# Recommender on one core: gathers by sample, grams of the next tile inside all layers, layer 4 inside the next layer 1

## The diff under test

The indices are laid out so that one gather fetches 128 successive pairs (sample, feature), and a bank of four gathers holds all features of 19 or 20 samples; a bank is copied to `zt` in up to three pieces. The grams of those samples follow their bank. For the tiles 1 to 3 both have places in all layers of the tile before. Layer 4 of a tile, and the turn ahead of it, lie inside layer 1 of the next. The loads of w3 and of the biases wait for the first tile's last gathers, and w3 is split during layer 2 of the first tile. The logits are transposed to four rows of 128, one sigmoid covers all, and one store of four rows replaces four stores of 128 single numbers.

```diff
-Z_GROUPS = [(f, min(ZG, N_CAT - f)) for f in range(0, N_CAT, ZG)]
-RING = 38
+GATHERS = TILES * N_CAT
+Z_BANKS = [(n, min(ZG, N_CAT - n)) for n in range(0, N_CAT, ZG)]
+SAMPLES = [(n + k) * P // N_CAT for n, k in Z_BANKS]
+READY = [0] + [m // Q for m in SAMPLES]
+RING = 40
...
-FEATURES_1 = [{1: [0], 3: [1], 6: [2]}, {0: [0], 1: [1], 4: [2]}, {0: [0], 1: [1], 3: [2], 7: [3]}, {}]
-FEATURES_2 = [{10: [3], 32: [4]}, {4: [3], 26: [4], 46: [5]}, {18: [4], 42: [5]}, {}]
-FEATURES_3 = [{4: [5], 16: [6]}, {10: [6]}, {2: [6]}, {}]
-TURN_2 = PRODUCTS_2 // 2 + 6
+STEPS = {
+    2: [("t", 0)], 5: [("g", 0)], 6: [("t", 1)], AT_2 + 4: [("g", 1)], AT_2 + 10: [("t", 2)], AT_2 + 18: [("g", 2)],
+    AT_2 + 27: [("t", 3)], AT_2 + 36: [("g", 3)], AT_2 + 42: [("t", 4)], AT_3 + 2: [("g", 4)], AT_3 + 5: [("t", 5)],
+    AT_3 + 10: [("t", 6)], AT_3 + 13: [("g", 5)], AT_3 + 15: [("g", 6)],
+}
+TURN_3, LAYER_4 = 0, 3
+TURN_2 = (PRODUCTS_2 // 2 + 6, 6)
+SPLIT_3 = (10, 20, 34, 44)
...
+        def bank_pieces(n):
+            b = n % NB
+            at, end = Z_BANKS[b][0] * P, (Z_BANKS[b][0] + Z_BANKS[b][1]) * P
+            first, last = -(-at // N_CAT), end // N_CAT
+            samples = zt[:].rearrange("p g q f -> p (g q) f")
+            bank = ft[:, n % 2, :]
+            pieces = [(samples[:, first:last, 0:N_CAT], bank[:, first * N_CAT - at:last * N_CAT - at].rearrange("p (s f) -> p s f", f=N_CAT))]
+            if at % N_CAT:
+                pieces.append((samples[:, first - 1, at % N_CAT:N_CAT], bank[:, 0:N_CAT - at % N_CAT]))
+            if end % N_CAT:
+                pieces.append((samples[:, last, 0:end % N_CAT], bank[:, last * N_CAT - at:end - at]))
+            return pieces
...
+            sp.wait_ge(gathered[0][NB - 1], 16 * Z_BANKS[NB - 1][1])
+            sp.dma_start(bc[:], bass.AP(tensor=rows_in.tensor, ...)).then_inc(rows_sem, 16)
-            for n in range(M1, SPLIT_LOADS):
-                sp.wait_ge(w1_in[2] if n < M1 + 2 else w_in[n - 2], 16)
+            for n in range(M1, SPLITS):
+                if n >= M1 + 1:
+                    at_least(sp, rows_sem if n == M1 + 1 else w_in[n - 2], 16)
                 load_to_split(n)
...
-            for t in range(TILES):
-                sp.wait_ge(probs_ready, t + 1)
-                sp.dma_start(out[t * P:(t + 1) * P, :], probs[:, t:t + 1]).then_inc(out_done, 16)
+            sp.wait_ge(probs_ready, 1)
+            sp.dma_start(out.rearrange("(t p) o -> t (p o)", p=P), probs[:]).then_inc(out_done, 16)
...
+            for n in range(GATHERS):
+                t, f = divmod(n, N_CAT)
+                if n >= RING:
+                    before, was = divmod(n - RING, N_CAT)
+                    pool.wait_ge(ft_ready, NB * before + was // ZG + 1)
+                pool.indirect_dma_start(
+                    out=rows[:, n % RING, :], out_offset=None, in_=emb.rearrange("c v e -> (c v) e"),
+                    in_offset=bass.IndirectOffsetOnAxis(ap=row_of[:, n:n + 1].bitcast(U32), axis=0),
+                ).then_inc(gathered[t % 2][f // ZG], 16)
...
+            def grams(t, b):
+                n = NB * t + b
+                if b == 0:
+                    pe.wait_ge(zt_dense, t + 1)
+                    at_least(pe, xb_ready, 2 * t)
+                pe.wait_ge(zt_dve if n % 2 else zt_act, n // 2 + 1)
+                if b > 0:
+                    pe.wait_ge(zt_act if n % 2 else zt_dve, (n - 1) // 2 + 1)
+                for g in range(READY[b], READY[b + 1]):
+                    r, k = divmod(g, HALF_G)
+                    for q in range(Q):
+                        last = pe.matmul(gp[32 * q:32 * (q + 1), r, NZ * k:NZ * (k + 1)], zt[:, g, q, :], zt[:, g, q, 0:NZ], ...)
...
             def layer_1(t):
                 for m in range(M1):
+                    next_tile(t, m)
...
+                    if t > 0 and m == TURN_3:
+                        turn(t - 1, 2)
+                    if t > 0 and m == LAYER_4:
+                        layer_4(t - 1)
...
-            for t in range(TILES - 1):
+            for t in range(TILES):
                 layer_1(t)
                 layer_2(t)
-                done = layer_3(t)
-                for g in range(done, done + TURN_AFTER):
-                    gram(t + 1, g)
-                turn(t, 2)
-                for g in range(done + TURN_AFTER, GROUPS):
-                    gram(t + 1, g)
-                layer_4(t)
-                transpose_pairs(t + 1)
+                layer_3(t)
+                if t < TILES - 1:
+                    transpose_pairs(t + 1)
...
+            pe.wait_ge(logits_ready, TILES)
+            pe.transpose(gp[0:TILES, 0, 0:P], logits[:], ident[:]).then_inc(row_ready, 1)
...
+    flat = a["r_cat_idx"].reshape(TILES, Q, GROUPS, N_CAT).transpose(0, 2, 1, 3).reshape(GATHERS, P)
```

More of the change, by code:

```diff
@@ L114, in build @@
                 wdf_sb = sb("wdf_sb", [P, 2, BOT[3]], where=first)
[L115 to L118, removed]
+                idx = sb("idx", [P, GATHERS], I32, where=first)
+                idx_clip = sb("idx_clip", [P, GATHERS], I32, where=first)
+                idx_neg = sb("idx_neg", [P, GATHERS], I32, where=first)
+                place = sb("place", [P, BLOCK], I32, where=first)
+                of_26 = sb("of_26", [P, 2, BLOCK], I32, where=first)
+                base = sb("base", [P, 2, BLOCK], I32, where=first)
             xp = sb("xp", [P, NZ, HALF], where=start)
@@ L134, in build @@
         tp = pb("tp", [P, 2, 512])
-        gp = pb("gp", [P, 4, 512])
+        ft = pb("ft", [P, 2, 512])
+        gp = pb("gp", [P, 2, 512])
         mp = pb("mp", [P, 2, 512])
@@ L145, in build @@
         rows_sem = sem("rows_sem")
-        w_in = [sem(f"w_in{n}") for n in range(SPLIT_LOADS)]
-        base_made = sem("base_made")
+        w_in = [sem(f"w_in{n}") for n in range(SPLITS)]
+        place_made = sem("place_made")
+        base_step = sem("base_step")
         ident_made = sem("ident_made")
@@ L150, in build @@
         idx_step = sem("idx_step")
-        gathered = [[sem(f"gathered{p}_{g}") for g in range(NG)] for p in range(2)]
+        gathered = [[sem(f"gathered{p}_{b}") for b in range(NB)] for p in range(2)]
         bot_ready = sem("bot_ready")
@@ L194, in pairs_of, with steps, pairs_bank @@
             return bass.AP(tensor=flat.tensor, offset=flat.offset + 33 * i0 + 32, ap=[list(flat.ap[0]), [33, n], [32, HALF]])
[L196 to L209, removed]
+        def bank_pieces(n):
[10 more added lines that the diff above has]
+            return pieces
+        def steps(t, place):
+            return STEPS.get(place, ()) if t < TILES - 1 else ()
+        def pairs_bank(t):
+            return ft[0:PC, NB * (t + 1) % 2, 0:PAIR_CHUNKS * P]
         def split_weights(n):
@@ L311, in dense_products @@
                 pe.matmul(mp[:, (m + 1) % 2, :], w1d[:, m * P:(m + 1) * P], dense_t[:], start=True, stop=True).then_inc(pre_ready, 1)
[L313 to L317, removed]
-                    at_least(pe, xb_ready, 2 * t)
[L319 to L337, removed]
-                    last.then_inc(gram_ready, 1)
+            def transpose_bank(t, b):
+                n = NB * t + b
+                first, count = Z_BANKS[b]
+                pe.wait_ge(gathered[t % 2][b], 16 * count * (t // 2 + 1))
+                at_least(pe, zt_dve if n % 2 else zt_act, n // 2)
+                for k in range(count):
+                    last = pe.transpose(ft[:, n % 2, k * P:(k + 1) * P], rows[:, (N_CAT * t + first + k) % RING, :], ident[:])
+                last.then_inc(ft_ready, 1)
@@ new lines, in grams @@
+            def grams(t, b):
+                n = NB * t + b
+                if b == 0:
+                    pe.wait_ge(zt_dense, t + 1)
+                    at_least(pe, xb_ready, 2 * t)
+                pe.wait_ge(zt_dve if n % 2 else zt_act, n // 2 + 1)
[4 more added lines that the diff above has]
+                    for q in range(Q):
+                        last = pe.matmul(gp[32 * q:32 * (q + 1), r, NZ * k:NZ * (k + 1)], zt[:, g, q, :], zt[:, g, q, 0:NZ],
+                                         start=True, stop=True)
+                if b == NB - 1:
+                    last.then_inc(gram_ready, 1)
@@ L340, in transpose_pairs, with next_tile @@
+            def next_tile(t, place):
+                for step, b in steps(t, place):
+                    if step == "t":
+                        transpose_bank(t + 1, b)
+                    else:
+                        grams(t + 1, b)
             def transpose_pairs(t):
@@ L347, in transpose_pairs @@
                     src = xp[:, IC * c:IC * (c + 1), :].rearrange("p i d -> p (i d)")
-                    last = pe.transpose(tp[0:PC, 1, c * P:(c + 1) * P], src, ident[:])
+                    last = pe.transpose(pairs_bank(t)[:, c * P:(c + 1) * P], src, ident[:])
                 last.then_inc(pairs_ready, 1)
@@ L367, in turn @@
                 for c in range(4):
```

(167 more changed lines are left out.)

49 lines of the change are left out of this document (20 added, 29 removed).

## The computation

```python
fm = emb_table[jnp.arange(N_CAT)[None, :], cat_idx]          # [512, 26, 128]
h = relu(dense_x @ Wd1 + bd1)                                # 13 -> 512
h = relu(h @ Wd2 + bd2)                                      # -> 256
dense = relu(h @ Wdf + bdf)                                  # -> 128
Z = concatenate([fm, dense[:, None, :]], axis=1)             # [512, 27, 128]
S = einsum('bie,bje->bij', Z, Z)
x = concatenate([S[:, iu, ju], dense], axis=-1)              # 351 + 128
x = relu(x @ Wt1 + bt1)                                      # -> 1024
x = relu(x @ Wt2 + bt2)                                      # -> 1024
x = relu(x @ Wt3 + bt3)                                      # -> 512
x = relu(x @ Wt4 + bt4)                                      # -> 256
return sigmoid(x @ Wo + bo)                                  # [512, 1]
```

## Where the time went without the edit

| | us |
|---|---|
| median of three runs | 210.7 (208.46 to 212.02) |
| the profiled execution, and its span | 208.52, 205.6 |
| busy: TensorE, GpSimd, VectorE, ScalarE | 163.3, 104.0, 63.8, 49.6 |
| TensorE busy in 0 to 60, 60 to 200 | 33.9, 129.5 |
| TensorE waiting for gathered rows between 28 and 62 | 12.0 |
| chain: TensorE, DMA, VectorE, issue, ScalarE | 61%, 19%, 7%, 5%, 3% |

### One profiled run, no edit

One profiled execution on the slowest core, in us unless ns is written; L12 is line 12 of the kernel. 1 busy time (PEld: TensorE's weight loads), 2 busy tenths in 40 slices (PEclk: granted clock), 3 DMA queues, 4 the chain that ended last, 5 costly groups with the idle time before them and its releaser, 6 DMA issues.

```text
span 205.6 us, 3860 instructions
## 1 busy us (share of the span) xinstructions
PE 163.3 (79%) x1744; PEld 122.5 (60%) x1744; DVE 63.8 (31%) x90; ACT 49.6 (24%) x82; POOL 104.0 (51%) x111
## 2 busy tenths in 40 slices
PE   2999992034379999896999989899998689998820
PEld 1334431024369788674988867698886579886510
DVE  3044408051154522315351321535241153122110
ACT  2455785040052211111421011231201111111100
POOL 3777878777777777777777777770000000000000
PEclk9999999555558999999999999999999999999985
DMA  3989987689543332444337444441000000000000
GB/s 103 323 233 299 285 198 181 132 253 364 177 55 51 49 54 51 51 58 56 57 51 46 58 57 54 56 60 14 0 0 0 3 6 0 0 0 0 0 0 0
DMA packets 8890, 17.66 MB, mean 86 GB/s; under 512 B 3249, under 2 KB 4529, under 8 KB 8746
## 3 DMA queue, kind: packets, MB, share of 16 engines
q0 software_dynamic: 3328, 6.82, 22.8%
q1 hardware_dynamic: 5546, 10.60, 15.3%
HBM read 17.41 MB, written 0.00 MB: 85 GB/s over the span
## 4 chain that ended last, share of the span: by engine, by line
PE 61%; DMA 19%; DVE 7%; issue 5%; ACT 3%; SPq 1%; DVEq 0%
PE mp L388 22%; DMA w<-in_wt 18%; PE mp L408 12%; PE tp L359 12%; PE gp L336 6%; PE gp L326 4%; DVE xb L608 3%; PE tp L368 3%; PE tp L348 1%; ACT a2h L505 1%; DMA idx<-in_cat_idx 1%; DVE raw L636 1%; PE mp L424 1%; ACT xt L497 1%; DVE xp L610 1%
## 5 line engine op out<-in xcount | busy, mean ns | idle before, releaser
L276 POOL DMA_INDIRECT rows<-in_emb,row_of x104 | 103.1, 992 | 34.0 <-issue 30.5
L326 PE MATMUL gp<-ident,rows 128*128 128x128 f32 x104 | 16.9, 288 | 12.0 <-DMA rows<-in_emb,row_of 12.0
L359 PE MATMUL tp<-xt,w 117*128 117x128 f32 x192 | 25.2, 287 | 1.5 <-ACT xt L497 1.2
L388 PE MATMUL mp<-w2h,a1h 128*128 128x512 f32 x64 | 26.1, 409 | 0.0
L388 PE MATMUL mp<-w2l,a1h 128*128 128x512 f32 x64 | 25.6, 399 | 0.0
L388 PE MATMUL mp<-w2h,a1l 128*128 128x512 f32 x64 | 25.6, 399 | 0.0
L359 PEld LDWEIGHTS tp<-xt,w 117*128 117x128 f32 x192 | 23.8, 201 | 2.4 <-ACT xt L497 1.5
L326 PEld LDWEIGHTS gp<-ident,rows 128*128 128x128 f32 x104 | 13.4, 149 | 15.9 <-DMA rows<-in_emb,row_of 13.3
L336 PE MATMUL gp<-zt 128*32 128x27 f32 x1024 | 14.2, 205 | 9.9 <-issue 7.9
L336 PEld LDWEIGHTS gp<-zt 128*32 128x32 f32 x1024 | 12.3, 120 | 13.0 <-issue 12.8
L486 ACT COPY zt<-gp 128x512 f32<-128x512 f32 (+1 forms) x16 | 8.6, 535 | 34.7 <-PE gp L326 34.7
(11 more groups left out here) (58 smaller groups left out, 156.9 us busy)
## 6 DMA issues: line engine op xcount, KB each, us to landing
w<-in_wt SPq DMA_DIRECT2D x13, 512.0 KB, 5.7
rows<-in_emb,row_of POOLq DMA_INDIRECT x104, 3.5
w<-in_wt SPq DMA_DIRECT2D x3, 468.0 KB
bc<-in_rows SPq DMA_DIRECT2D x1, 1024.0 KB
wd_sb<-in_wd SPq DMA_DIRECT2D x1, 512.0 KB, 3.4
w1d<-in_wt SPq DMA_DIRECT2D x1, 512.0 KB, 5.9
wdf_sb<-in_wdf SPq DMA_DIRECT2D x1, 128.0 KB, 4.1
out<-probs SPq DMA_DIRECT2D x4, 0.5 KB, 7.7
```

The source lines that it names most:

```text
L276: pool.indirect_dma_start(out=rows[:, n % RING, :], out_offset=None, in_=emb.rearrange("c v e -> (c v) e"), in_offset=bass.IndirectOffsetO ...
L326: last = pe.transpose(gp[:, g % 4, n * P:(n + 1) * P], rows[:, (N_CAT * t + f0 + n) % RING, :], ident[:])
L359: last = pe.matmul(tp[:, m // 4, (m % 4) * P:(m % 4 + 1) * P], w1[0:PC, k, m * P:(m + 1) * P], xt[0:PC, k, :], start=(k == 0), stop=(k == ...
L388: last = pe.matmul(mp[:, h, :], a[:, k, :], w[:, k, cols], start=(k == 0 and part == 0), stop=(k == M1 - 1 and part == 2))
```

## Measured

The edit saved 12.2% of the run time.

The changed kernel takes 184.2 us (median of four runs, 183.4 to 185.4) against 210.8 us: a ratio of 0.878, 95% interval 0.868 to 0.887. Its profiled execution took 183.38 us, with a span of 181.6. TensorE is busy as long as before (165.2 against 163.3 us), but in a span that is 24.0 us shorter: 91% of it instead of 79%. The medians differ by 26.5 us: the profiled execution of the kernel before was one of its quickest (208.5), and where its slower executions lose the rest is not shown. By stretches TensorE was busy for 36.1 us in 0 to 60 and 127.2 us in 60 to 200 in the kernel before, not 33.9 and 129.5 as its table has it.

The account below looks back on a forecast made before the run. The prediction took the gathers as the floor: last tile's layer 1 at about 148 us plus 1.5 for gaps, sigmoid's end 181, store 3, span 183, plus 2.9 above the span gives 186 us, between 180 and 192.

Parts of the forecast that it names:

- With w3 behind the first tile's gathers, layer 1 starts at about 46 instead of 59.: First tile's start: layer 1 follows once gather 26 has landed and the last banks are through, about 46 us, not 59.
- The floor is the gathers; TensorE's work per tile is a tie.: Later tiles: 26 gathers take 33.7 us, TensorE's products, transposes and grams about 33.5 us, so the gathers set the floor.
- The block transposes of 1.59 us now lie under products.: Last gather's landing to layer 1: 6 us counted, with the block transposes of 1.59 us hidden under products.
- 1.5 us for instruction gaps and lost ties.: Allowance of 1.5 us, added to about 148 us for the start of the last tile's layer 1.
- From layer 1 to the sigmoid's end 181, the store 3 us, span 183.: Last tile: 29.2 us as before, plus layer 4 2.0 and a turn 0.7, less 0.7, ends at 181; store 3.
- The way to no gain, a slower gather.: Gather issue: the new row order makes each gather take 1.55 us instead of 1.30; time about 211 us.

## Looking back

### Why the time came out as forecast, and where the reasons were wrong

The main cause of the gain is that the grams no longer stand in one row behind everything else. A bank of gathers holds whole samples, so a bank's grams can run as soon as it has landed, between products that TensorE has to do anyhow. By the spans, the 24.0 us are 12.75 at the start of layer 1 for the first tile (46.43 instead of 59.18), 6.26 over the next three starts (103.0 instead of 109.26 from the first to the fourth), less 1.35 for the last tile (30.54 instead of 29.19), and 6.3 at the store. With only the later grams put back together behind layer 3, the kernel took 196.4 us: their spreading alone is worth 12.2 us, nearly half of the 26.5 us between the medians, and twice what the three tiles gained, since the rest of the change makes these tiles slower without it. With only the first tile's grams put back behind its last gathers, the kernel took 187.9 us, 3.7 us more.

The forecast was 186 us, between 180 and 192; measured were 184.2. Point by point:

**"With w3 behind the first tile's gathers, layer 1 starts at about 46 instead of 59."** The time is right (46.4), the cause is wrong, and this is the step that failed. With w3 loaded and split as early as before, and the rest of the change kept, layer 1 began at 47.4 and the kernel took 184.9 us. With w3 late alone, in the kernel before, it took 207.3 us. The largest part of the early start is that the grams follow their banks. When the last gather has landed, 1.1 us of grams are left, and before they were 4.4 us at 1.2 GHz with a hole of 4.0 us in which TensorE waited for nothing that the profile shows. With the first tile's grams alone put back behind its last bank, the start fell back by 4.8 us and the time rose by 3.7. The forecast took the chain of the kernel before, which led through a split of w3 and the copy behind it, for the whole reason. But TensorE waited 1.6 us for that copy, and the grams with their hole, which stood in the same chain just behind it, took 8.4 us. The time came out because the forecast let layer 1 follow the last gather with only the last copies between, which the grams behind their banks made possible and the late w3 did not: with w3 late alone, layer 1 began at 56.6.

**"The floor is the gathers; TensorE's work per tile is a tie."** The numbers were right: tiles of 34.9, 33.8 and 34.2 us against 33.7 for 26 gathers. But TensorE set the pace and not the gathers. After 45 us it never waits for one. When a kernel with the loads of w3 early began layer 1 2.6 us later, its last sigmoid was 2.5 us later: gathers that were the floor would have swallowed that. The last tile's layer 1 was forecast at 149.5 and began at 149.4; that is luck, because both paces happen to give nearly the same place.

**"The block transposes of 1.59 us now lie under products."** The mechanism is right and the size was too small. What lies under products now is the whole way from the last gram to the next tile's first product, and with it the clock. With the grams in three bunches, the last of them at the end of layer 3, there was no hole, and yet the time was 191.8 us, 7.6 us above the kernel after. From the last gram to the next layer 1 it was 3.2 us a tile with only the pairs in it, against 1.0 us behind the last products in the kernel after: 6.5 us in three tiles. A wait of 1.0 us for a gather is in the 7.6 too. At the end of the first tile TensorE worked 0.37 us of two, at the end of the second 0.84 of two, and behind the first and the third its granted clock was 0.50 to 0.68 over 4 us (0.50 is 1.2 GHz, 1.00 is 2.4 GHz), where it is 1.00 in the kernel after. In the kernel before layer 4 ran in that gap (1.99 us from 94.8 on), and the clock stayed at 1.00 there. The change takes that work away into the next layer 1, where it stands on TensorE's path (1.73 us a tile); the last products of layer 3 have taken its place in the gap. No run put layer 4 back there.

**"1.5 us for instruction gaps and lost ties."** The holes, 7.9 us in the kernel before, are gone entirely: in tiles 1 to 3, with at most some 40 gram matmuls between larger products, and in the first tile, with at most 72 in one row, TensorE no longer ran out. All later grams together brought back holes of 1.4 and 1.6 us, and three bunches had none. Bunches against one row are worth 4.6 us, the holes and whatever else a long row costs together. That the missing thing is instructions is read from the queue that carries them: all eleven holes, in the four kernels that have any, ended 2.2 to 2.7 us behind the start of a transfer of 0.02 MB on that queue (in the kernel before 51.2 and the hole's end at 53.70, 92.3 and 94.57, 126.8 and 129.23, 161.8 and 164.15). No run took the transfers away by themselves. The Trainium skill's "Runtime: NRT & Kernel Launch", "Instruction fetch mechanics", says that a sequencer fetches blocks of 256 instructions while it executes, and that the cost is mostly hidden. By the records a tile's grams are 512 instructions (256 matmuls and 256 weight loads) in under 5 us of work, and here it was not hidden.

**"From layer 1 to the sigmoid's end 181, the store 3 us, span 183."** The last tile took 30.5 us from layer 1 to the sigmoid's end, where the forecast's terms are 31.2 to 31.5; the sigmoid ended at 179.97. The store took 1.63 us in place of 7.97. The terms add up to 184 and not to 183, a slip that the shorter store happens to cover. Four rows of 512 bytes instead of 128 single numbers is the only difference in what follows the sigmoid; the other three stores of before, in the middle of the run, also took 7.6 to 8.1 us to land, so it was not the program's end that was slow. The Trainium skill's "DMA: Bandwidth & Descriptors", "Specifications", gives 512 bytes as the smallest piece at full rate, with a read-modify-write below it. The two times agree with that, but no run shows the mechanism. The store alone, in the kernel before, wasn't tried.

**The way to no gain, a slower gather.** It did not happen: 104 gathers from 4.0 to 137.7 us, as from 4.2 to 137.8 before.

Of the 1.8 us between forecast and median, but for rounding, the shorter span accounts for 1.4 (181.6 instead of 183) and the time above the span for 1.1 (1.8 us in the profiled execution instead of 2.9), less 0.8 by which the median lies above the profiled execution. Read off the chains, the first tile's 12.75 us are 3.0 by which the transposes of the last gathers begin earlier (41.04 instead of 44.05), 2.45 from there to the start of the last grams (0.69 instead of 3.14, the wait for the copy behind the split included), and 7.3 in the grams with their hole (1.15 instead of 8.44). The single reversals do not add up to that: the grams alone gave back 4.8, w3 0.9, and in the kernel before w3 gave 2.6. The hole was 1.7 us long where the first tile's grams were put back and 4.8 where w3 alone was late, and the gathers landed 2 us apart. What lets the gathers land earlier stays open.

### What to carry to other kernels

Order gathered data so that a chunk of it can be used whole, and put the small matmuls that it feeds between large ones; that takes away the wait for the last chunk, the row that runs out of instructions, and the idle gap at once. When a stretch of a chain holds a wait and, behind it, a row of work with a hole, price them all before naming the cause: here w3 late alone was worth 1.0% of the medians, and the whole change without it 11.5%, against 12.2% with both. Before moving work out of a gap, look at what then keeps TensorE busy there, since the clock is lost along with the gap.

### What the runs showed of the hardware

In long rows of grams TensorE stopped for 0.6 to 4.8 us, after 103 to 236 matmuls of the row in the trace, each with its weight load, in all four kernels that have such rows. In the two long holes (4.03 us in the kernel before, 4.75 with w3 alone late) the transfer of instructions began 1.5 and 2.3 us after TensorE had stopped, in the nine others (0.55 to 2.29 us) at the stop or before it. The DMA engines were 93% and 90% busy in the two long holes, but 86% in one of 1.69 us, and between nothing and 54% in the others, so that their load by itself does not tell the length; it was not tried by itself. The last tile's row with the later grams together ran 256 matmuls in 2.67 us without a hole; a transfer had begun at 154.6 us, 1.6 us ahead of the row.

The gathers moved the same 6.82 MB in both orders, but their packets took 22.8% of the 16 DMA engines' span in the kernel before (22.1% with w3 alone late) and 13.7 to 14.7% in all six kernels that gather by sample. From 64 to 108 us, with the other loads done, the DMA engines were busy for 0.38 of the time before and 0.20 after, at 54 and 52 GB/s. In the old order the 128 rows of a gather come from one table of the 26, in the new one from all of them; no run shows why that is cheaper, and the pace of issue, 1.30 us a gather, did not change with it.

In the kernel before, a hole of 1.84 us at the end of the first tile was followed by layer 4, and the granted clock stayed at 1.00. In the same place with w3 late, a hole of 2.29 us was followed by a clock of 0.50 from 94 to 96 us, which cost 1.35 us in layer 4 alone (3.34 instead of 1.99).
